# Hosting keys and values in five places, and a router in its experts' block

**Trace summary.** One profiled execution on the slowest core, in us unless ns is written; L12 is line 12 of the kernel. 1 busy time (PEld: TensorE's weight loads), 2 busy tenths in 40 slices (PEclk: granted clock), 3 DMA queues, 4 the chain that ended last, 5 costly groups with the idle time before them and its releaser, 6 DMA issues. The chain is left out here.

```text
span 1792.0 us, 41190 instructions
## 1 busy us (share of the span) xinstructions
PE 1591.9 (89%) x16490; PEld 1215.2 (68%) x16490; DVE 1211.0 (68%) x2401; ACT 788.2 (44%) x1856; POOL 613.7 (34%) x526
## 2 busy tenths in 40 slices
PE   5986888999988959999999498999989879999998
PEld 3443366555675759999997374566668768689997
DVE  4577889680077448888881316677759867677888
ACT  1222642121133324344442234788827722476664
POOL 2330300000020066666643303587528745203210
PEclk8997989999899969999999798999989979999999
DMA  9990059401043555555538771555500000001001
GB/s 292 321 322 12 1 179 214 128 13 30 2 141 89 153 193 210 204 199 210 193 132 195 188 229 60 184 166 161 168 25 1 1 27 17 13 1 42 24 7 48
DMA packets 143213, 214.84 MB, mean 120 GB/s; under 512 B 38128, under 2 KB 116528, under 8 KB 137136
## 3 DMA queue, kind: packets, MB, share of 16 engines
q1 hardware_dynamic: 106848, 104.06, 20.2%
q0 software_dynamic: 10368, 58.47, 9.8%
q10 hardware_dynamic: 25808, 49.68, 9.5%
HBM read 164.91 MB, written 47.25 MB: 118 GB/s over the span
## 5 line engine op out<-in xcount | busy, mean ns | idle before, releaser
L286 PE MATMUL ps<-kv_ctx,kv_w 128*128 128x257 f32 x512 | 133.1, 396 | 43.2 <-PEq L1824 19.3
L2000 DVE TENSOR_TENSOR f_hL<-f_hr,f_hH 128x512 fp32r<-128x512 f32 x92 | 135.4, 1526 | 46.8 <-ACT f_hH L1951 46.7
L2158 POOL TENSOR_TENSOR a_pr<-a_pr,a_inv 128x1028 f32<-128x1028 f32 x64 | 121.6, 1900 | 72.8 <-DVE a_inv L2278 72.5
L286 PEld LDWEIGHTS ps<-kv_ctx,kv_w 128*128 128x128 f32 x512 | 94.4, 195 | 64.7 <-issue 33.9
L290 PE MATMUL ps<-kv_w,kv_ctx 128*128 128x256 f32 x512 | 124.8, 387 | 13.8 <-ACT b_kv L310 9.3
L96 PE MATMUL ps<-f_xTH,f_w1H 128*128 128x256 f32 x368 | 108.0, 293 | 18.9 <-issue 18.2
L2248 ACT ACTIVATE a_pr<-ps,a_neg 128x257 f32<-128x257 f32 x256 | 117.7, 477 | 2.6 <-DVE a_neg L2298 2.6
L290 PEld LDWEIGHTS ps<-kv_w,kv_ctx 128*128 128x128 f32 x512 | 95.1, 192 | 32.4 <-ACT b_kv L310 13.9
L1512 POOL TENSOR_TENSOR b0m_pm<-b_dr,b_gates 128x256 f32<-128x256 f32 x16 | 13.2, 830 | 296.5 <-SPq L1477 270.1
L97 PE MATMUL ps<-f_xTL,f_w1H 128*128 128x256 f32 x368 | 106.0, 288 | 0.0
L98 PE MATMUL ps<-f_xTH,f_w1L 128*128 128x256 f32 x368 | 105.9, 288 | 0.0
(11 more groups left out here) (421 smaller groups left out, 4532.0 us busy)
## 6 DMA issues: line engine op xcount, KB each, us to landing
a_kv<-kv SPq DMA_DIRECT2D x64, 513.0 KB, 3.6
a_ctxT<-in_ctxT SPq DMA_DIRECT2D x32, 514.0 KB, 7.8
a_ctxR<-in_ctx SPq DMA_DIRECT2D x32, 512.0 KB
kv<-b_kv ACTq DMA_DIRECT2D x31, 513.0 KB, 5.7
kv_ctx<-in_ctxT ACTq DMA_DIRECT2D x61, 257.0 KB, 4.0
kv<-f_raw ACTq DMA_DIRECT2D x15, 513.0 KB, 11.3
outs<-f_yo SPq DMA_DIRECT2D x23, 256.0 KB, 2.1
kv<-f0r_kv ACTq DMA_DIRECT2D x9, 513.0 KB
```

The costliest lines, as they stand in the source:

```text
L286: done = e.matmul(out[:, 0:NK], self.w[:, 0, c, cols(part)], ctx[:, c, :], start=(c == 0), stop=(c == DC - 1))
L2000: e.tensor_tensor(h[1][:, j % 2, 2 * q:2 * q + 2, :], hr[:, q, :, :], h[0][:, j % 2, 2 * q:2 * q + 2, :].bitcast(F32), ALU.subtract).then_ ...
L2158: e.tensor_tensor(pr[:, b % 3, :, :], pr[:, b % 3, :, :], inv[:, b % 2, :].unsqueeze(2).to_broadcast([P, HG, NK]), ALU.mult).then_inc(*p_p ...
```

**Timings so far.**

- median of 3 runs: 1798.58 us (1791.22 to 1802.54)
- the profiled execution: 1793.83 us
- span of its profile: 1792.0 us
- TensorE busy: 1591.9 us (89%)
- VectorE busy: 1211.0 us (68%)
- ScalarE busy: 788.2 us (44%)
- GpSimd busy: 613.7 us (34%)
- mean granted TensorE clock: 0.941

**Computes.**

```python
def _L0_ffn_ref(x, W1, W2, Wr):                 # 8 experts, 1024 hidden, 2 of 8 chosen
    probs = softmax(einsum('btd,ed->bte', x, Wr))
    topk_vals, topk_idx = top_k(probs, 2)
    router_weights = topk_vals / topk_vals.sum(-1, keepdims=True)
    gate = einsum('btk,btke->bte', router_weights, one_hot(topk_idx, 8))
    h = silu(einsum('btd,efd->btef', x, W1))
    y = einsum('btef,edf->bted', h, W2)
    return einsum('bte,bted->btd', gate, y)

def _L1_xattn_ref(Q, K, V, Wq, bq, Wk, bk, Wv, bv, Wo, bo):
    q = _split_heads(Q @ Wq.T + bq)
    k = _split_heads(K @ Wk.T + bk)             # K = V = ctx_1024: known from the start
    v = _split_heads(V @ Wv.T + bv)
    attn = softmax(einsum('bhqd,bhkd->bhqk', q, k) / 4)
    return merge_heads(einsum('bhqk,bhkd->bhqd', attn, v)) @ Wo.T + bo

x = x + _L0_xattn_ref(_layernorm(x), ctx_1024, ...)
x = x + _L0_attn_ref(_layernorm(x), ...)        # the delta rule
x = x + _L0_ffn_ref(_layernorm(x), ...)
x = x + _L1_xattn_ref(_layernorm(x), ctx_1024, ctx_1024, ...)
x = x + _L1_attn_ref(_layernorm(x), ...)
x = x + _L1_ffn_ref(_layernorm(x), ...)
```

**Change tried.** The 64 hosted batches are spread as 2, 29, 9, 12 and 12: two in the tail of the first cross attention, 29 in the delta stage, 9 in the router, 12 at the mixture's end and 12 in the second cross attention. Two places for a batch on its way to DRAM (`A.own`) now belong to no layer, so a stage can end before they are stored; the experts add three places of their own. Router and experts share one block. In it the router keeps its sequence of operations, but TensorE has 5, 7 and 5 hosted parts at three points where it had 9 and 8 at two, the token list is one matmul row of 46 columns in place of two, and the first gather of weights waits for their row numbers alone. TensorE does the hidden products of block 0 before it turns the rows of block 1. At the end eight pairs at a time have a place (RING of 4 tiles, two pairs each) in place of four, and the last two batches (TAIL) leave PSUM behind the next norm.

```diff
-AHEAD = (31, 9, 15, 9)
+AHEAD = (2, 29, 9, 12, 12)
...
+class Room(Layer):
+
+
+    def __init__(self, Y, tag):
+        super().__init__(Y.K, tag, Y.side)
+        self.Y = Y
+
+    def sig(self, who, name):
+        return self.Y.sig(who, name)
...
+class KvPlace:
+
+
+    def __init__(self, Y, at, name):
+        self.at, self.st, self.used = at, Y.sig("dma", name), 0
+
+    def free(self, e):
+        if self.used:
+            e.wait_ge(*self.st.at(16 * self.used))
+
+    def store(self, e, out):
+        e.dma_start(out, self.at).then_inc(*self.st.up(16))
+        self.used += 1
...
-    def host(self, Y, count, banks, kv):
-
-        self.first, self.last = self.last, self.last + 3 * count
-        self.banks, self.kv = banks, kv
-        self.st = [Y.sig("dma", f"kv{s}") for s in range(len(kv))]
+        self.own = [KvPlace(Y, at, f"kv{n}") for n, at in enumerate(places(Y.sb("kv", [P, 2, KV])))]
+        self.formed = self.taken = self.last = 0
+        self.hosts = []
+
+    def host(self, count, banks, kv):
+
+        self.hosts.append((self.last, banks, kv))
+        self.last += 3 * count
+
+    def host_of(self, j):
+        return [h for h in self.hosts if h[0] <= j][-1]
...
+            place = kv[(b - first // 3) % len(kv)]
+            src = self.K.ps[:, banks[(j - first) % len(banks)], :]
             e.wait_ge(*self.mm.at(j + 1))
-            if part == 0 and own >= len(self.kv):
-                e.wait_ge(*self.st[s].at(16 * (own // len(self.kv))))
+            if part == 0:
+                place.free(e)
...
-                e.dma_start(self.K.kv[b], kv).then_inc(*self.st[s].up(16))
-
-    def end(self, e):
-        many, count = len(self.kv), (self.last - self.first) // 3
-        for s in range(many):
-            e.wait_ge(*self.st[s].at(16 * ((count - s + many - 1) // many)))
+                place.store(e, self.K.kv[b])
...
+    A = K.keys
+    A.host(AHEAD[0], (6, 7), A.own)
...
+                A.pe(e, 3 * AHEAD[0])
...
+                A.act(e, 3 * AHEAD[0] - 2)
                 K.norms["b0"].act(e)
+                A.act(e, 2)
...
-        A.host(Y, AHEAD[0], (6, 7), places(sb("kv", [P, 2, KV])))
+        A.host(AHEAD[1], (6, 7), A.own)
...
-                ahead.pe(e, 20)
+                ahead.pe(e, 14)
...
-                ahead.act(e, 56)
+                ahead.act(e, 50)
...
-                ahead.end(e)
...
-    WIDE = FC0 * D
+    WIDE, RING, TAIL = FC0 * D, 4, 6
     with Layer(K, "f0") as Y:
         sb = Y.sb
-        xr = sb("xr", [P, NT, D])
+        kv1 = KvPlace(Y, sb("kv1", [P, KV])[:, :], "kv1")
         slot = sb("slot", [P, 2 * NT], I32)
         token = sb("token", [P, CHUNKS], I32)
         weight_row = sb("wrow", [P, BLOCKS], I32)
         gates = sb("gates", [P, 2, NT])
+        raw1 = sb("raw1", [P, 2, WIDE])
+        w1 = [sb(f"w1{n}", [P, 2, DC, FC * P], F32R) for n in "HL"]
+        xg = sb("xg", [P, 4, H, D])
...
-        with Layer(K, "f0r") as Z:
+        with Room(Y, "f0r") as Z:
...
-            A.host(Z, AHEAD[1], (6, 7), places(Z.sb("kv", [P, 3, KV])))
+            A.host(AHEAD[2], (6, 7), A.own + [kv1])
...
-            with K.nc.Block() as block:
-                @block.sync
-                def _(e):
-                    e.dma_start(wr[:, :, :], features(I["L0_ffn_Wr32"])).then_inc(*ld_r.up(16))
...
-                    A.pe(e, 2)
-                    T.pe(e, lambda t: A.pe(e, (t + 1) % 2), ld_r.at(16))
-                    A.pe(e, 9)
...
-                    A.pe(e, 8)
...
+        kv2, kv3 = (KvPlace(Y, at, f"kv{n + 2}") for n, at in enumerate(
+            places(place1[:, 0:2 * KV].rearrange("p (s n) -> p s n", s=2))))
+
+        A.host(AHEAD[3], (0, 1, 2, 3), A.own + [kv2, kv3, kv1])
+        assert AHEAD[3] % 5 == 2
+        yg = place2[:, 0:2 * RING * D].rearrange("p (t k n) -> p t k n", k=2, n=D)
...
+                e.wait_ge(*v_row.at(3))
                 gather1(0)
                 e.wait_ge(*st_r.at(16 * NT))
+                e.wait_ge(*v_token.at(1))
                 gather_rows(0)
-                gather2(0)
-                gather_rows(1)
                 gather1(1)
                 high1(0)
+                gather_rows(1)
+                e.wait_ge(*v_gates.at(1))
+                gather2(0)
...
-                for n in range(2 * NT):
-                    if n >= 4:
-                        e.wait_ge(*v_x.at(n - 3))
-                    t, k = n // 2, n % 2
-                    e.indirect_dma_start(yg[:, n % 4, :], None, K.outs, bass.IndirectOffsetOnAxis(
-                        slot[:, k * NT + t:k * NT + t + 1], 0)).then_inc(*ld_g[n % 4].up(16))
+                for t in range(NT):
+                    if t >= RING:
+                        e.wait_ge(*v_x.at(2 * (t - RING) + 2))
+                    for k in range(2):
+                        e.indirect_dma_start(yg[:, t % RING, k, :], None, K.outs, bass.IndirectOffsetOnAxis(
+                            slot[:, k * NT + t:k * NT + t + 1], 0)).then_inc(*ld_g[t % RING].up(16))
...
+                A.pe(e, 2)
+                T.pe(e, lambda t: A.pe(e, (t + 1) % 2), ld_r.at(16))
+                A.pe(e, 5)
+                e.wait_ge(*v_ch.at(2))
+                e.wait_ge(*T.lg.at(1))
+                out = K.ps[:, 0, 0:(NT + 1) * E]
+                e.matmul(out, K.under, chosen[:, :, :].rearrange("p t e -> p (t e)"), start=True, stop=False)
+                for t in range(NT):
+                    later = NT - t
+                    done = e.matmul(out[:, (t + 1) * E:], K.ones, chosen[:, t:t + 1, :].to_broadcast([P, later, E]),
+                                    start=False, stop=(t == NT - 1))
+                done.then_inc(*t_at.up())
+                A.pe(e, 7)
+                e.wait_ge(*v_named.at(1))
+                for n in range(2 * NT):
+                    if n % 8 == 0:
+                        e.wait_ge(*v_at_lane.at(n // 8 + 1))
+                    done = e.matmul(K.ps[:, 1, 0:CHUNKS], at_lane[:, n, :], named[:, n, :],
+                                    start=(n == 0), stop=(n == 2 * NT - 1))
+                done.then_inc(*t_named.up())
+                A.pe(e, 3 * AHEAD[2] - 22)
                 turn(0)
-                for j in range(BLOCKS + 1):
+                hidden(0)
+                turn(1)
+                for j in range(1, BLOCKS + 1):
                     if j + 1 < BLOCKS:
                         turn(j + 1)
                     if j < BLOCKS:
                         hidden(j)
-                    if j:
-                        outputs(j - 1)
-                A.pe(e, 3 * AHEAD[2])
+                    outputs(j - 1)
+                A.pe(e, 3 * AHEAD[3])
...
+                A.act(e, 3 * AHEAD[3] - TAIL)
                 K.norms["a1"].act(e)
-                A.end(e)
+                A.act(e, TAIL)
+                for place in (kv1, kv2, kv3):
+                    place.free(e)
...
+                e.wait_ge(*v_middle.at(2))
+                e.wait_ge(*v_at_chunk.at(1))
+                e.tensor_tensor(named[:, :, :].rearrange("p (k t) c -> p k t c", k=2),
+                                at_chunk[:, :, :].rearrange("p (k t) c -> p k t c", k=2),
+                                middle[:, :].unsqueeze(1).unsqueeze(3).to_broadcast([P, 2, NT, CHUNKS]), ALU.mult).then_inc(*v_named.up())
...
+                e.wait_ge(*t_named.at(1))
+                e.tensor_scalar(token[:, :], K.ps[:, 1, 0:CHUNKS], float(ROWS // 2), None, ALU.add).then_inc(*v_token.up())
...
+                for t in range(NT):
+                    e.wait_ge(*ld_g[t % RING].at(32 * (t // RING + 1)))
+                    for k in range(2):
+                        if k:
+                            e.wait_ge(*v_x.at(2 * t + 1))
+                        e.scalar_tensor_tensor(K.x[:, t, :], yg[:, t % RING, k, :], gates[:, k, t:t + 1], K.x[:, t, :],
+                                               ALU.mult, ALU.add).then_inc(*v_x.up())
+                    K.norms["a1"].tile(e, t, v_x.at(2 * t + 2))
...
-            A.host(Z, AHEAD[3], (6, 7), places(Z.sb("kv", [P, 3, KV])))
+            kv1 = KvPlace(Z, Z.sb("kv1", [P, KV])[:, :], "kv1")
+            A.host(AHEAD[4], (6, 7), A.own + [kv1])
...
-                    A.pe(e, 3 * AHEAD[3] - 18)
+                    A.pe(e, 3 * AHEAD[4] - 18)
```

More of the change, by code:

```diff
@@ L275, in pe @@
             b, part = divmod(j, 3)
-            s, many = b % self.SLOTS, len(self.banks)
-            ctx, out = self.ctx[s], self.K.ps[:, self.banks[(j - self.first) % many], :]
+            first, banks, _ = self.host_of(j)
+            s, many = b % self.SLOTS, len(banks)
+            ctx, out = self.ctx[s], self.K.ps[:, banks[(j - first) % many], :]
             if j == 0:
@@ L281, in pe @@
                 e.wait_ge(*self.ld_c[s].at(16 * (b // self.SLOTS + 1)))
-            if j - self.first >= many:
+            if j - first >= many:
                 e.wait_ge(*self.ev.at(j - many + 1))
@@ L1817, in experts_0 @@
         A = K.keys
```

(71 more changed lines are left out.)

188 lines of the change are left out of this document (43 added, 145 removed).

**After the run.** Faster: a run takes 1.0% less time than it did.

The changed kernel took 1776.66 us (median of 6 runs, 1772.32 to 1781.42), the kernel before in the same comparison 1795.12 us (1787.94 to 1802.54). The ratio is 0.9897, with a 95% interval of 0.9866 to 0.9928: 18.5 us less. A second comparison gave 0.9925 (0.9898 to 0.9953), 13 us less. The profiled execution took 1781.42 us.

The account below looks back on a forecast made before the run. It took TensorE's idle time around the router, and DMA-bound gathers at the mixture's end, as the limits. Terms: -15 - 14 + 11 - 7 + 2 = -23 us, so 1776 us, with 8 chances in 10 between 1759 and 1790.

Parts of the forecast that it names:

- The mixture's end, forecast 14 us less: Mixture's end: three batches fewer and eight tiles of places move the end from about 1025 to about 1011, 14 us less.
- Three batches more in the last host, forecast 11 us: Last host, where TensorE is nearly always busy: three more hosted batches at 3.6 us each cost 11 us.
- The seam, forecast 15 us: Around the router: some 6 us from the earlier count and 9 from the boundary and the gather, 15 us less.
- The earlier count: Router: five hosted parts ahead of the counting matmuls in place of nine, some 6 us less.
- The boundary and the gather: Router to experts: a block boundary removed and first weights gathered before the tokens are known, 9 us less.
- The first stages, forecast 5 us less: Two batches fewer in the TensorE-bound delta stage give 7 us; two in the first stage's tail cost 1 or 2.
- The way to the other side: Gathers stay DMA-bound, freed router time uncovers other waits, last host costs 11 us: 1804 us; slower by over 1%: 0.04.

Follow-up runs that it names:

- the one with the ratio 0.9893: Changed kernel with hosted batches as 2, 29, 9, 15, 9, three moved from the last host back to the mixture's end, eight gather places kept; ratio 0.9893.

**Why the prediction was right, and where it was wrong.**

The forecast was 1776 us with a range of 1759 to 1790, and 1776.66 us was measured. The kernel before ran at 1795.12 us in that comparison, not 1798.58, so the change gained 18.5 us (ratio 0.9897) where 23 were forecast, and 13 us (0.9925) in a second comparison. That the time fits to 1 us is partly luck: the base was 3.5 us lower than assumed, and the two profiles differ by only 12.7 us.

**The main cause.** The largest part of the net gain comes from the seam of router and experts: from the router's first norm tile to the last output product of the experts it took 374.0 us before and 366.7 after, 7.3 us less of the 12.7 between the profiles. A smaller share comes from the stages ahead of the router (2.9 us), and the mixture's end and the head behind it give 1.6 us together. The seam's share is read from the marks; no run isolates it. From the router's first norm tile to the first hidden product it took 72.9 us before and 61.3 after, and 60.4 to 62.7 us in six more profiles with the new seam. A kernel with the new seam and the new places of the first batches, but with 15 and 9 hosted batches in place of 12 and 12, three places for them on their way to DRAM in place of five, and none of them left behind the norm, has an end and a head about as long as ever (139.3 us in sum against 141.6 before), and still gained all of it: 0.9895 (0.9857 to 0.9934). The other way round, the eight gather places alone on the kernel before gained nothing that can be measured: 0.9991 (0.9967 to 1.0016). Undoing a part of the seam left 0.9948 (0.9921 to 0.9976) with two blocks and 0.9959 (0.9935 to 0.9983) with the old places of the hosted parts, against 0.9897 and 0.9925 for the whole in other comparisons; these intervals overlap the second one's, and it is the marks that tell them apart. And the seam does not make the gain whatever else is done: with a place for only four gathered pairs it was as short as in the others (366.1 us), but end and head took 146.0 us and nothing was gained (1.0024).

A higher granted clock is a rival. In the second comparison its mean over the executions was 0.946 in the changed kernel and 0.941 in the kernel before, and in either kernel a line through its executions gives 1.1 us less for 0.001 more, so an estimated 5 of the 13 us go with it. It was higher than that of the kernel before beside it in all eight such comparisons of the changed kernel and its variants, by 0.007 in the one with the ratio 0.9893 and by 0.001 in the one with four places, which gained nothing. It can be an effect as well as a cause: in the last 18 us of the mixture before, where TensorE waits, the granted clock was 0.51. And behind the first scores, where all do the same work, the kernel before took 705.0 us, with the eight gather places alone 703.5, and the nine profiles of the changed kernel and its variants have 702.1 to 711.0, so there nothing was gained. How much of the gain it makes stays open.

**The mixture's end, forecast 14 us less: right in size, incomplete in its reason.** It went from 82.0 to 68.1 us. I had taken DMA traffic as the bound and three batches fewer as the remedy, with the places as help. The 2.6 us of full DMA share that I gave each batch stood on no row: by its 770 KB at the 232 GB/s of the window below it is an estimated 3.3 us, and the share fell by 15 us in all, from 71 to 56.

With four places and 12 batches the end took 77.0 us and the whole gain was lost (1.0024), so the places are needed. And with the eight places alone, all 15 batches and the old three places for them on their way to DRAM, VectorE finished 20 us earlier behind the last output product and then waited 9.43 us for ScalarE and 5.21 for the block (0.9991). The end is the longer of two chains, the gathers on GpSimd and VectorE and the hosted batches on TensorE and ScalarE, and the change had to shorten both.

The traffic counts all the same, through the time that a gather takes to land. With four places in the kernel before it was 8.8 us in the median, but 2.7 to 3.9 us for the last six, when the hosted batches were done; with four places and 12 batches it was 6.1 to 10.0 us beside the batches (4.0 for the very first) and 2.6 to 2.8 us behind them. Eight rounds of four gathers at 8.8 us are an estimated 70 us, and the kernel before issued its 32 over 73.4 us (948.79 to 1022.18). So what bound the gathers was their places times the time to land, and the batches lengthened that time. The gathers of the kernel with four places and 12 batches that were issued from 925 to 963 and from 967 to 990 (count, median us to landing):

```profile
f_raw<-outs,f_slot POOLq DMA_INDIRECT x16, 7.3
...
f_raw<-outs,f_slot POOLq DMA_INDIRECT x16, 2.8
```

The DMA engines were full while the batches ran, as this window of the kernel before shows:

```profile
955.00:995.00 40.00, 33.99 (x150) 27.34 (x148) 10.88 (x30) 11.43 (x26) 13.16 (x14) 1.00 1.03 232
```

The Trainium skill, "DMA: Bandwidth & Descriptors", section "Issuing engines are not separate DMA queues", says that transfers started by different engines run on the same 16 DMA engines and interleave. The traces agree: in the kernel with four places and 12 batches, all but the first of the gathers that GpSimd starts take 6.1 us or more beside ScalarE's loads and stores, and 2.8 us or less without them.

**Three batches more in the last host, forecast 11 us: right.** The head took 71.9 and 72.8 us with 12 batches in two profiles of the changed kernel (69.0 to 72.3 in four kernels close to it) and 58.3 to 61.5 us with 9 in five. So the end's 13.9 us and the head's 12.3 nearly cancel. With eight gather places the three batches need not have moved: back at the mixture's end they left it at 64.1 and 72.0 us, and the median was 10 us under that of the changed kernel beside it, with intervals that overlap (0.9895, 0.9925).

**The seam, forecast 15 us: the direction was right, the size and a part of the mechanism were not.** This is the term that was mis-sized. It brought 11.6 us up to the first hidden product and 7.3 us net. The way from the choices to the first hidden product falls into four steps; the last two columns are the changed kernel with router and experts in two blocks again, and with nine, eight and no hosted parts in the router:

| step, us | before | after | two blocks | nine, eight, none |
|---|---|---|---|---|
| choices to the end of the count | 9.0 | 5.4 | 5.4 | 9.0 |
| to the token list | 15.4 | 14.3 | 14.3 | 14.2 |
| to the turning of the first rows | 10.2 | 7.7 | 10.2 | 7.3 |
| to the first hidden product | 7.1 | 3.0 | 3.0 | 2.7 |

The earlier count was to bring 6 us and brought 3.6. I had read 609.84, a row in the middle of the count, as its start; it began at 607.76, 5.1 us behind the choices, so 6 us were not there to be had. The boundary and the gather were to bring 9: putting the two blocks back takes 2.5 us of it away, and the token list, now one row of products, came about 1 us sooner. The largest step, 4.1 us, is one that I had not named: the order of GpSimd's work. Before, GpSimd cast the first weights behind seven gathers, 12.4 us behind the token list, and VectorE waited for that with the low halves that the hidden products need. After, it casts them behind four, one of them issued long before, 4.4 us behind the token list. VectorE in the kernel before:

```profile
641.32 2.29 DVE L1982 TENSOR_TENSOR f_w1L<-f_raw,f_w1H 128x2048 fp32r<-128x2048 f32 x1 [13.08 <-POOL f_w1H L1843]
```

No run put the old order back whole; with two gathers, the rows of block 1, moved ahead of the cast, the last step grew from 3.0 and 3.4 us (the changed kernel) to 4.1. Then 4.2 us of the 11.6 were given back before the last output product, a step that I had set to zero. Timeline of VectorE in the changed kernel, the low halves of the first weights:

```profile
625.44 2.29 DVE L1925 TENSOR_TENSOR f_w1L<-f_raw,f_w1H 128x2048 fp32r<-128x2048 f32 x1 [5.11 <-POOL f_w1H L1747]
...
639.65 2.28 DVE L1925 TENSOR_TENSOR f_w1L<-f_raw,f_w1H 128x2048 fp32r<-128x2048 f32 x1
...
657.51 2.28 DVE L1925 TENSOR_TENSOR f_w1L<-f_raw,f_w1H 128x2048 fp32r<-128x2048 f32 x1
```

Before, these stood at 641.32, 654.62 and 667.74, so the lead over it shrinks from 15.9 to 15.0 and to 10.2 us within two blocks; after that both kernels turn a block in 12.96 us. Fetching the rows of block 1 earlier did not help (303.7 against 304.0 us for all blocks): TensorE waited 3.71 us for VectorE instead. What exactly would hold the lead stays open.

**The first stages, forecast 5 us less: about right.** The router's first norm tile came 2.9 us earlier in the profile. Moving the two batches back alone was not tried, and profiles of kernels that are equal up to there put this mark between 555.3 and 568.5 us, on different chips, and the two without the move at 571.4 and 566.7. So its share is known only roughly.

**The way to the other side** (the gathers stay slow, bound by DMA, and the last host costs more than the seam gains, so 1804 us) did not come. With four places for pairs the gathers did stay slow, for want of places, and the kernel took 1.0024 of the time before.

**What to carry to other kernels.**

When work of a later stage is hosted in a gap, find both chains that must end before the block does, and count the places of each; widening one alone moves the wait to the other, and a gain in one stage can be paid back where the hosted work lands. Place hosted parts behind the short request that another engine is waiting for, and behind the issue of the gather that will be waited for, not ahead of them; and on the engine that issues the gathers, do the cast that the first product needs before the gathers that it does not. When a wait is read from a timeline, take the first row of the group that ends it, not one from its middle. And read a change of 1% stage by stage between the starts of the same instructions, as the sum can be right while its terms are not.

**What the runs showed of the hardware.**

One kernel's runs differ by 1% with the granted clock. The changed kernel's ten runs in the second comparison ranged from 1767.96 us at a mean clock of 0.956 to 1785.91 us at 0.944. The same instructions can differ by 8 us in one stage alone: from the last group of the delta stage's first products to the first fusion products it was 113.3 us in the changed kernel and 105.1 in the one that differs only in the router's hosted parts. Windows of the changed kernel:

```profile
230.00:260.00 30.00, 27.59 (x543) 22.48 (x540) 24.38 (x40) 11.65 (x19) 0.00 (x0) 0.84 0.60 200
260.00:290.00 30.00, 28.07 (x611) 22.98 (x610) 27.09 (x56) 7.63 (x15) 0.00 (x0) 0.96 1.00 199
290.00:320.00 30.00, 25.56 (x156) 19.65 (x156) 26.25 (x70) 8.15 (x17) 0.00 (x0) 0.87 1.05 186
```

and of the other one:

```profile
230.00:260.00 30.00, 30.00 (x660) 24.66 (x659) 29.83 (x46) 11.91 (x21) 0.00 (x0) 1.00 0.70 231
260.00:290.00 30.00, 29.63 (x531) 24.18 (x527) 27.47 (x70) 9.20 (x18) 0.00 (x0) 1.00 1.07 235
290.00:320.00 30.00, 27.16 (x82) 16.36 (x83) 29.31 (x62) 5.26 (x11) 0.00 (x0) 0.94 0.60 135
```

The granted clock, the third number from the right, is 0.84, 0.96 and 0.87 against 1.00, 1.00 and 0.94 in the other; the two profiles come from different comparisons. Much of it goes with the comparison: from the very last of those first products on, the stage took 95.1 to 97.4 us in the four kernels of one chip, and 98.9 to 102.7 us in the four kernels of the other that are equal up to there. Stages in which nothing was changed thus move by as much as the change under study, and only kernels of one chip can be compared by them.

GpSimd starts an indirect gather of 128 rows every 1.25 us when it waits for nothing (938.53, 939.80, 941.06 and 942.31 in the changed kernel), so 32 of them take 40 us at the least; the end with eight places is at 45 to 50 us of issue, not far above it.
